# Self-attention of a decoder kernel: scores by 32-row tiles in four row groups, first projections a step earlier, masked queries on VectorE

## The edit

- The rows of the query and key projections are permuted, so that each quarter of 32 partitions holds two heads of either chunk. A score matmul reads the 32 partitions of its quarter alone, and the queries are masked for 2 heads instead of 8. Quarter j writes bank j; the four quarters alternate in the order of issue.
- VectorE makes the masked queries in one operation per chunk (add the bias, multiply with the scaled mask) straight from PSUM; the unmasked copy of the queries and GpSimd's operations are gone.
- All four causal-mask matmuls and all 16 score products stand together at the head of a step, ahead of everything else of TensorE in it. The order of the other work changes as the diff shows.
- The transpose of x, the first projections and the rotation work on sequence i+2 in step i, the second projections still on i+1. x has four buffers, and its transpose goes to another part of PSUM.
- The rotation's products take two operations of VectorE in place of six; the last scaling of the rows and the store of sequence i-1 move one step later.

```diff
-    x = [st.sb(f"x{k}", [ROWS, D]) for k in (0, 1)]
+    x = [st.sb(f"x{k}", [ROWS, D]) for k in range(4)]
...
-    hm = st.sb("hm", [P, HPC])
+    hm = st.sb("hm", [P, 2])
+    hms = st.sb("hms", [P, 2])
     pc = st.sb("pc", [P, 3, 2, ROWS])
     psn = st.sb("psn", [P, 3, 2, ROWS])
     rot = st.sb("rot", [P, 3, KC, ROWS])
-    qT = st.sb("qT", [P, KC, ROWS])
     kT = st.sb("kT", [P, KC, ROWS])
-    qm = st.sb("qm", [P, KC, HPC, ROWS])
+    qm = st.sb("qm", [P, KC, 2, ROWS])
...
+    in_prj = prj[:, :, :].rearrange("p w (c n) -> p w c n", c=KC)
+    xT_at = ps_p[:, 1, D:D + KC * ROWS]
...
-                if at.on(2):
+                if at.on(4):
                     need(sp, s["xb"], i + 1)
-                    need(sp, s["xT_ps"], i + 1)
-                    sp.dma_start(x[at.slot(2)][:, :], x_in[i + 2]).then_inc(x_landed[at.slot(2)], 16)
-                if at.on(-1):
-                    need(sp, s["xo"], i)
-                    sp.dma_start(x_out[i - 1], xo[at.slot(-1)][:, :]).then_inc(stored[at.slot(-1)], 16)
+                    sp.dma_start(x[at.slot(4)][:, :], x_in[i + 4]).then_inc(x_landed[at.slot(4)], 16)
+                if at.on(-2):
+                    need(sp, s["xo"], i - 1)
+                    sp.dma_start(x_out[i - 2], xo[at.slot(-2, 2)][:, :]).then_inc(stored[at.slot(-2, 2)], 16)
...
-            pipeline(sp, SEQS, 2, 1, 2, body)
+            pipeline(sp, SEQS, 4, 2, 4, body, ring=4)
...
+            pool.tensor_scalar(hms[:, :], hm[:, :], HD ** -0.5, None, ALU.mult).then_inc(s["hms"], 1)
             pool.wait_ge(s["zeros"], 6)
-            def body(i, half, par, pre, main, post):
-                if main:
-                    need(pool, x_landed[par], landed(half))
+            def body(at):
+                i = at.i
+                if at.on(-2):
+                    need(pool, s["ve"], i - 1)
+                    need(pool, s["xo"], i - 2)
+                    pool.tensor_tensor(rstd[:, :], ve[:, :], minus_half[0:ROWS, :], ALU.pow).then_inc(s["rstd"], 1)
+                if at.on(0):
+                    need(pool, x_landed[at.slot(0)], at.landed(0))
                     need(pool, s["y_sb"], i - 1)
-                    pool.tensor_tensor(xb[par][:, :], x[par][:, :], bo[0:ROWS, :], ALU.add).then_inc(s["xb"], 1)
-                if pre:
-                    need(pool, s["rope_mul"], i + 2)
-                    need(pool, s["v_ps"], i + 1)
+                    pool.tensor_tensor(xb[at.slot(0, 2)][:, :], x[at.slot(0)][:, :], bo[0:ROWS, :], ALU.add).then_inc(s["xb"], 1)
+                if at.on(2):
+                    need(pool, s["rope_mul"], i + 3)
+                    need(pool, s["v_ps"], i + 2)
                     pool.tensor_tensor(rot[:, :, 0, :], pc[:, :, 0, :], psn[:, :, 1, :], ALU.add)
                     pool.tensor_tensor(rot[:, :, 1, :], pc[:, :, 1, :], psn[:, :, 0, :], ALU.subtract).then_inc(s["rope"], 1)
-                    need(pool, s["q_sb"], i + 2)
-                    need(pool, scores[3], i + 1)
-                    for c in range(KC):
-                        done = pool.tensor_tensor(qm[:, c, :, :], qT[:, c, :].unsqueeze(1).to_broadcast([P, HPC, ROWS]),
-                                                  hm[:, :].unsqueeze(2).to_broadcast([P, HPC, ROWS]), ALU.mult)
-                        done.then_inc(s["qm"], 1)
-                if post:
-                    need(pool, s["ve"], i)
-                    need(pool, s["xo"], i - 1)
-                    pool.tensor_tensor(rstd[:, :], ve[:, :], minus_half[0:ROWS, :], ALU.pow).then_inc(s["rstd"], 1)
-            steps(pool, body)
+            pipeline(pool, SEQS, 2, 2, 4, body, ring=4)
...
-            def bank_scores(j, i):
-                if j % 2 == 0:
-                    need(pe, s["qm"], 2 * i + 1 + j // 2)
+            def all_scores(i):
+                need(pe, s["q_sb"], i + 1)
                 need(pe, s["k_sb"], i + 1)
-                need(pe, pt_sb[j], i)
-                pe.matmul(ps_s[0:ROWS, j, 0:4 * ROWS], identb[0:ROWS, 0:ROWS], causalb[:, :, :], start=True, stop=False)
+                for j in range(4):
+                    need(pe, pt_sb[j], i)
+                    pe.matmul(ps_s[0:ROWS, j, 0:4 * ROWS], identb[0:ROWS, 0:ROWS], causalb[:, :, :], start=True, stop=False)
                 for g in range(4):
-                    h = 4 * j + g
-                    done = pe.matmul(ps_s[0:ROWS, j, g * ROWS:(g + 1) * ROWS], qm[:, h // HPC, h % HPC, :],
-                                     kT[:, h // HPC, :], start=False, stop=g == 3)
-                done.then_inc(scores[j], 1)
+                    for j in range(4):
+                        done = pe.matmul(ps_s[0:ROWS, j, g * ROWS:(g + 1) * ROWS], qm[32 * j:32 * j + 32, g // 2, g % 2, :],
+                                         kT[32 * j:32 * j + 32, g // 2, :], start=False, stop=g == 3)
+                        if g == 3:
+                            done.then_inc(scores[j], 1)
             def bank_transposes(j, i):
...
+            def body(at):
+                i = at.i
+                if at.on(0):
+                    all_scores(i)
+                if at.on(-1):
                     need(pe, s["v_sb"], i)
                     need(pe, s["oT2_sb"], i - 1)
...
+                if at.on(2):
+                    need(pe, x_landed[at.slot(2)], at.landed(2))
+                    need(pe, s["rope_mul"], i + 2)
                     need(pe, s["v_sb"], i + 1)
+                        done = pe.transpose(xT_at[:, c * ROWS:(c + 1) * ROWS], x[at.slot(2)][:, c * P:(c + 1) * P], ident[0:ROWS, 0:ROWS])
+                    done.then_inc(s["xT_ps"], 1)
+                if at.on(1):
...
                     done.then_inc(s["qk_ps"], 1)
+                if at.on(-1):
+                    need(pe, s["oT_sb"], i)
+                    need(pe, s["y_sb"], i - 1)
+                    for j in range(4):
+                        done = pe.transpose(ps_o[0:ROWS, 1, j * P:(j + 1) * P], oT[:, j, :], ident[:, :])
+                    done.then_inc(s["otr_ps"], 1)
+                if at.on(0):
+                    bank_transposes(0, i)
+                if at.on(1):
+                    need(pe, s["xT_sb"], min(i + 3, SEQS) if isinstance(i, int) else i + 3)
                     for c in range(KC):
                         done = pe.matmul(ps_p[0:ROWS, 1, 0:D], rot[:, 2, c, :], w2[:, 2, c, :], start=c == 0, stop=c == KC - 1)
                     done.then_inc(s["v_ps"], 1)
+                if at.on(0):
+                    bank_transposes(1, i)
+                if at.on(-1):
+                    need(pe, s["o_sb"], i)
+                    for c in range(KC):
+                        done = pe.transpose(ps_o[:, 0, c * ROWS:(c + 1) * ROWS], o[:, c * P:(c + 1) * P], ident[0:ROWS, 0:ROWS])
+                    done.then_inc(s["oT2_ps"], 1)
+                if at.on(2):
+                    need(pe, s["xT_sb"], i + 3)
+                    need(pe, s["q_sb"], i + 2)
+                    need(pe, s["k_sb"], i + 2)
+                    need(pe, s["v_sb"], i + 2)
+                    for w in range(3):
+                        for m in range(KC):
+                            for c in range(KC):
+                                done = pe.matmul(prj[:, w, m * ROWS:(m + 1) * ROWS], w1[:, w, c, m * P:(m + 1) * P], xT[:, c, :],
+                                                 start=c == 0, stop=c == KC - 1)
+                    done.then_inc(s["prj1"], 1)
+                if at.on(0):
+                    bank_transposes(2, i)
                     bank_transposes(3, i)
+                if at.on(-1):
+                    need(pe, s["oT2_sb"], i)
+                    for c in range(KC):
+                        done = pe.matmul(ps_o[0:ROWS, 1, 0:D], oT2[:, c, :], wo[:, c, :], start=c == 0, stop=c == KC - 1)
+                    done.then_inc(s["y_ps"], 1)
+            pipeline(pe, SEQS, 2, 1, 4, body, ring=4)
...
+            def body(at):
+                i = at.i
+                if at.on(-1):
                     need(act, s["o_ps"], i)
                     need(act, s["otr_ps"], i - 1)
                     act.activation(oT[:, :, :], ps_o[:, 0, 0:4 * ROWS].rearrange("p (g n) -> p g n", g=4), ACT.Copy).then_inc(s["oT_sb"], 1)
+                if at.on(2):
+                    need(act, s["xT_ps"], i + 3)
+                    need(act, s["prj1"], i + 2)
+                    act.activation(xT[:, :, :], xT_at.rearrange("p (c n) -> p c n", c=KC), ACT.Copy).then_inc(s["xT_sb"], 1)
+                if at.on(0):
                     exponentials(0, i)
                     exponentials(1, i)
...
+            def body(at):
+                i = at.i
+                if at.on(0):
                     shift((0, 1), i)
+                if at.on(1):
+                    if isinstance(i, int) and i == -1:
+                        dve.wait_ge(s["w_in"], 112)
+                        dve.wait_ge(s["hms"], 1)
+                    need(dve, s["qk_ps"], i + 2)
+                    need(dve, scores[3], i + 1)
```

(107 more changed lines are left out.)

3 lines of the change are left out of this document (removed).

## What the kernel has to compute

```python
def _L0_attn_ref(x, wq, wk, wv, in_proj_w, in_proj_b, out_w, out_b):
    q = _rope(x @ wq.T)
    k = _rope(x @ wk.T)
    v = _rope(x @ wv.T)
    wqi, wki, wvi = jnp.split(in_proj_w, 3, axis=0)
    bqi, bki, bvi = jnp.split(in_proj_b, 3, axis=0)
    qh = (q @ wqi.T + bqi).reshape(b, m, h, hd)
    kh = (k @ wki.T + bki).reshape(b, m, h, hd)
    vh = (v @ wvi.T + bvi).reshape(b, m, h, hd)
    scores = jnp.einsum('bqhd,bkhd->bhqk', qh, kh) / jnp.sqrt(jnp.float32(hd))
    scores = jnp.where(causal, scores, jnp.float32(-jnp.inf))
    attn = jax.nn.softmax(scores, axis=-1)
    o = jnp.einsum('bhqk,bkhd->bqhd', attn, vh).reshape(b, m, d)
    return o @ out_w.T + out_b
```

## Where the time went without the edit

| what | value |
|---|---|
| median of 3 runs | 1661.0 us (1657.27 to 1663.48) |
| profiled execution, its own time | 1654.6 us |
| its span | 1652.9 us |
| PE busy | 1333.8 us (81%), 11474 instructions |
| PEld busy | 1134.4 us (69%) |
| DVE busy | 979.9 us (59%) |
| ACT busy | 605.4 us (37%) |
| POOL busy | 853.7 us (52%) |
| self-attention stage | about the first 240 us |

### Its profile

One profiled execution on the slowest core, in us unless ns is written; L12 is line 12 of the kernel. 1 busy time (PEld: TensorE's weight loads), 2 busy tenths in 40 slices (PEclk: granted clock), 3 DMA queues, 4 the chain that ended last, 5 costly groups with the idle time before them and its releaser, 6 DMA issues. The chain is left out here.

```text
span 1652.9 us, 37761 instructions
## 1 busy us (share of the span) xinstructions
PE 1333.8 (81%) x11474; PEld 1134.4 (69%) x11475; DVE 979.9 (59%) x3206; ACT 605.4 (37%) x1397; POOL 853.7 (52%) x876
## 2 busy tenths in 40 slices
PE   7999967899998529999999689589989994289930
PEld 6999955788887427878788578469878893156620
DVE  3666654577887444333343378467888893265546
ACT  2343422554553222222222189335444442033310
POOL 3444437677774352676750155566776743112246
PEclk9999986999999759999999899689999997589975
DMA  3000006766766152222200142377666641912223
GB/s 122 17 15 15 15 21 179 181 178 175 184 164 188 33 227 102 102 102 102 102 25 25 31 122 63 90 210 190 179 183 164 171 122 40 373 55 76 78 82 105
DMA packets 123771, 190.30 MB, mean 115 GB/s; under 512 B 36738, under 2 KB 108282, under 8 KB 121082
## 3 DMA queue, kind: packets, MB, share of 16 engines
q1 hardware_dynamic: 102046, 103.82, 21.9%
q10 hardware_dynamic: 12016, 48.18, 10.6%
q0 software_dynamic: 9584, 36.74, 6.4%
HBM read 133.99 MB, written 57.80 MB: 116 GB/s over the span
## 5 line engine op out<-in xcount | busy, mean ns | idle before, releaser
L1041 ACT ACTIVATE xa_pT<-xa_ps_t 121x400 f32<-121x400 f32 (+1 forms) x384 | 180.5, 504 | 195.4 <-PE xa_ps_t L884 190.7
L884 PE MATMUL xa_ps_t<-xa_qs,xa_ks 112*121 112x200 f32 (+1 forms) x768 | 155.9, 308 | 13.7 <-POOL xa_qs L786 11.6
L865 PE MATMUL xa_ps_s<-xa_ks,xa_qs 96*100 96x362 f32 x512 | 136.3, 348 | 25.0 <-DMA xa_qs<-qd 14.2
L786 POOL TENSOR_TENSOR xa_qs<-xa_nzT,xa_w_pick 16x800 fp32r<-16x800 f32 x64 | 98.4, 1537 | 105.6 <-ACT xa_nzT L1029 68.0
L884 PEld LDWEIGHTS xa_ps_t<-xa_qs,xa_ks 112*121 112x121 f32 (+1 forms) x768 | 127.7, 188 | 25.9 <-issue 8.4
L1099 DVE TENSOR_REDUCE xa_nmx<-xa_ps_s 100x2 f32<-100x722 f32 x128 | 115.0, 905 | 41.4 <-PE xa_ps_s L865 40.8
L1107 DVE CUSTOM_DVE_ANT_0 xa_junk<-xa_ps_s,xa_mb 100x361 bf16<-100x361 f32 x256 | 125.4, 529 | 13.9 <-issue 13.7
L1682 DVE TENSOR_TENSOR ff_h<-ff_ps_u,ff_rg 128x512 f32<-128x512 f32 x64 | 44.3, 692 | 117.3 <-PE ff_ps_u L1600 74.6
L1630 PE MATMUL ff_ps_y<-w_split,ff_hT_hi 128*128 x256 | 98.4, 418 | 6.9 <-DVE ff_hT_lo L1686 5.2
L845 POOL DMA_INDIRECT xs<-xa_xo,r_slot x64 | 65.7, 1026 | 69.4 <-DVE r_slot L1200 57.7
L2083 POOL TENSOR_TENSOR ff_rstd<-ff_ve,ff_minus_half 128x1 f32<-128x1 f32 x40 | 30.4, 759 | 135.9 <-DVE ff_ve L2189 135.9
(11 more groups left out here) (316 smaller groups left out, 3914.0 us busy)
## 6 DMA issues: line engine op xcount, KB each, us to landing
xa_ks<-kd ACTq DMA_DIRECT2D x192, 181.0 KB, 3.9
kd<-xa_kp SPq DMA_DIRECT2D x64, 362.0 KB, 3.5
w_raw<-in_ff_w POOLq DMA_DIRECT2D x4, 3072.0 KB, 10.3
xa_ctx<-in_ctxT SPq DMA_DIRECT2D x32, 361.0 KB, 4.3
xa_qs<-qd SPq DMA_DIRECT2D x192, 50.0 KB, 2.2
ff_x<-xs SPq DMA_DIRECT2D x72, 128.0 KB, 2.0
w_first<-in_ff_w POOLq DMA_DIRECT2D x3, 3072.0 KB, 11.1
ys<-ff_y SPq DMA_DIRECT2D x72, 128.0 KB, 1.7
```

The lines of the kernel that those rows point to most:

```text
L786: pool.tensor_tensor(qs[k][rows, h, :, :, :].rearrange("p r g n -> p (r g) n"), nzT[h][rows, :].unsqueeze(1).to_broadcast([ONES, 8, ROWS]) ...
L865: done = pe.matmul(ps_s[0:ROWS, 2 * (p % 2) + r, 0:KEYS_EVEN], qs[at.slot(1)][0:PACK, p // 4, r, p % 4, :], ks[k][0:PACK, p, :], start=Tru ...
L884: done = pe.matmul(ps_t[0:kn, u % 2, g * 2 * ROWS:(g + 1) * 2 * ROWS], ks[k][0:PACK + ONES, 2 * t + g, k0:k0 + kn], qs[at.slot(0)][0:PACK ...
L1041: act.activation(pT[at.slot(0, 2)][0:kn, 4 * t:4 * t + 4, c, :], ps_t[0:kn, u % 2, 0:QUAD].rearrange("p (h n) -> p h n", h=4), ACT.Exp).th ...
```

## A guess before measuring

TensorE was taken to bound the self-attention stage: 1.9 us less over about 14 full steps gives 27 us, filling and draining give back 3 us, likeliest sum -24 us. Predicted 1637 us, range 1624 to 1661.

## Measured

Faster: a run takes 1.5% less time than it did.

The changed kernel takes 1634.1 us (median of 4 runs, 1632.21 to 1637.18), against 1660.98 us before (median of 4, 1657.27 to 1663.48): 26.9 us less, a ratio of 0.9845 with a 95% interval of 0.9826 to 0.9863. The forecast was 1637 us. The profiled execution took 1632.41 us, with a span of 1630.7 us; that of the kernel before has 1652.9 us, 22.2 us more.

The account below looks back on a forecast made before the run.

Parts of the forecast that it names:

- TensorE bounds the stage: Self-attention stage: TensorE, busy 39.77 of 40 us at full clock, is the bound; only shortening its step counts.
- Row groups overlap: Score products of 16 heads: if row groups overlap, they fall from 3.5 to about 0.9 us a step.
- a chain of dependent work in the step: Inside the step: maxima and subtractions on VectorE, exponential, transposes and copy nearly bind once TensorE's work is about 10.6 us.
- The forecast step: Self-attention stage: a step of 11.1 to 11.5 us, 1.9 us less.
- The strongest doubt: Score products: loads of the 100-column weights might not overlap across row groups; scores then stay near 3 us a step.
- The projections fill TensorE while the softmax runs: Inside the step: projections occupy TensorE while the softmax chain runs until the banks are free; no separate size given.
- GpSimd's masking was off the path: Query masks on GpSimd, 2 x 1.52 us a step: removal is worth nothing in itself and only makes room.
- Filling and draining cost 3 us together: Ends of the self-attention stage: the deeper pipeline starts the scores later and gives back an estimated 3 us.
- the forecast 27 us in 14: Self-attention stage: 1.9 us less a step over about 14 full steps gives 27 us.
- The forecast was 24: Whole change: the likeliest sum, leaning to overlap of row groups, is -24 us.
- Nothing behind the barrier changes: Work behind the barrier: no change in time.
- The way to slower: Row groups don't overlap, scores block unhidden before softmax, chain exceeds step by 0.3 us, longer fill: 1670 us; slower 0.08.

## Review

### Why the prediction came out right, and which of its terms were off

The main cause: TensorE is the bound of the self-attention stage, its step fell from 13.23 to 11.21 us because the score products of four row groups run at once, and the first projections and rotation of a step sooner let it use that time. Neither half gains anything by itself. The new order with products over 128 rows took 1662.3 us and the row groups in the old order 1662.8 us, where the kernel before took 1659.3 us beside them; both together took 1634.1 us beside its 1661.0 us.

**TensorE bounds the stage: right.** It was busy 39.77 of 40 us before and is busy 39.73 of 40 us after.

**Row groups overlap: right; the size per step came out right by luck, as two errors offset each other.** The prediction took the scores from 3.5 to about 0.9 us. The after term held: 32 instructions in 0.96 us. The before term was counted from blocks of eight that each show 0.87 us; but such a block's last stretch lies under the next instructions. With all 32 over 128 rows in one block they took 2.99 us. So the saving is 2.03 us, not 2.6 us, and it explains the step: 13.14 us with full rows in the new order, 11.21 us with row groups, 1.93 us less. The other error: a chain of dependent work in the step (softmax, transposes, copy) was to hold it above TensorE's own work, for which 10.6 us was expected. It takes nothing, as TensorE has no idle time left; its own work is 11.2 us. The forecast step, 11.1 to 11.5 us, was met. The overlap itself was tested by letting the instructions of one group follow each other: the block went to 2.26 us, the step to 12.50 us and the kernel to 1655.7 us, a ratio of 0.9967 [0.9947, 0.9986] where the change has 0.9845. By the step, alternation is worth 1.29 of the 2.02 us. What is left in series is overlap too: nine of those 32 instructions start 4 to 6 ns after another, and inside one row group the starts lie 88 to 89 ns apart, as over 128 rows. With the groups alternating, four start within 20 ns and the next four some 88 ns after them. Each group also writes its own PSUM bank, but a change of bank alone brings no overlap: over 128 rows the block changes its bank every eight instructions, and its starts stay 85 to 90 ns apart.

The Trainium skill, TensorEngine Tiling, section Key Properties, says that different tiles can load weights and multiply in parallel. The trace agrees: it has 32 loads of 100 columns in 0.80 us, where over 128 rows they took 2.99 us. The strongest doubt was that these loads would queue up. By the rule of the Trainium skill, TensorE: Matmul & The Clock Gate, section LDWEIGHTS (columns divided by 1.2, in ns), one such load takes 83 ns, an estimate that would make 2.7 us of 32 loads in series; 0.80 us was measured, so they overlap.

**The projections fill TensorE while the softmax runs: right, and decisive.** In the old order the second projections need the rotation of the same step. With the row groups put there alone, TensorE's busy time fell to 35.36 of 40 us, but it stood idle 1.43 us a step in front of the second projections, and the step stayed at 13.15 us. When these projections read a rotation made a step earlier, with all work the same, the step was 11.72 us and the kernel took 1638.2 us. The prediction's sum gave the whole gain to the scores and didn't name this wait as the thing that the reordering removes.

**GpSimd's masking was off the path: right.** With GpSimd making the 2-head masks again the changed kernel took 1633.2 us, ratio 0.9851 against 0.9845. These masks take GpSimd 0.52 us per chunk. The 8-head ones of 1.52 us weren't tried in a step of 11.2 us; in the 13.14 us step of the new order over 128 rows GpSimd made them, and TensorE waited for nothing.

**Filling and draining cost 3 us together: wrong in both parts, which nearly offset each other.** The first value product starts 6.5 us later (40.55 against 34.05 us). Part of it is the clock: in the profiled execution, after TensorE had stood idle for 1.76 and 1.37 us between 12 and 16 us, the granted clock was 0.50, the level of 1.2 GHz, from 16 to 32 us, where the kernel before had 0.50 from 16 to 20 and 0.78 from 20 to 24 us. In the profile of the kernel whose masks GpSimd makes, the clock was 1.00 all through that stretch, and the value product started at 38.41 us; about 4.4 us remain for the deeper pipeline, and a little more if the low clock of the kernel before is counted. First to last value product shrank from 195.2 to 163.8 us, by 31.4 us: 26.0 us in the first 13 steps, against the forecast 27 us in 14, and 5.4 us in the last two, where the projections of later sequences have fallen out. So filling alone cost twice the 3 us, and draining, which the forecast took as a cost, gave most of that back. The sum, 31.4 - 6.5 = 24.9 us, is close to the 25.2 us by which the stage's last scaling starts earlier. The forecast was 24; that it came so near is in part luck.

**Nothing behind the barrier changes: not quite, in the profiled executions.** From the stage's last scaling to the end lie 1415.9 us before and 1418.8 us after, so their spans differ by 22.2 us where the stage gained 25.2 us. With the groups in series it was 1425.1 us, with the new order over 128 rows 1421.6 us and with row groups in the old order 1424.3 us. In the last two the stage's last scaling stands at 237.2 and 238.1 us, nearly where it was before (237.0 us), so most of the 3 us that they took longer lies behind the stage. The mean granted clock of a whole execution was 0.901 to 0.906 in 24 runs of the kernel before and 0.894 to 0.898 in the four of the changed kernel, which fits; what lowers it wasn't tested, and there is one profiled execution of each kernel. The 26.9 us are between medians, and single runs of one kernel lie some 5 us apart.

**The way to slower** needed row groups that don't overlap. Even the groups in series stayed below the time of before, and full rows in the new order, all scores in one block ahead of the softmax, cost only 0.29% (0.10% to 0.48%), most of it behind the stage.

### What to carry to other kernels

When a full engine is relieved, ask what it will wait for next: shortening its work by 2 us a step was worth nothing until a dependency of the same step was moved to the step before, and moving it was worth nothing while the engine was full. Products that contract over few rows should be spread over row groups and alternate between them. Each group wrote its own PSUM bank here; a shared bank wasn't tried. To size a block of matmuls, take the distance between starts, or one long block, and not the sum of short blocks with their tails.

### What the runs showed of the hardware

- A product over 32 rows is not shorter in a stream than one over 128 rows; the gain of row groups is overlap alone. Between starts lie 85 to 90 ns over 128 rows and 88 to 89 ns inside one row group (after the first gap). With four groups alternating, four instructions start 6 to 7 ns apart, and each next four start 88 to 89 ns after the four before. With the groups in series nine of 32 start 4 to 6 ns after another. The Trainium skill, TensorE: Matmul & The Clock Gate, section Why this matters for your kernels, holds that a single matmul over 32 rows takes as long as one over 128 rows and that the gain comes from tiles that run at once; the trace agrees.
- Going from full-array causal masks to row groups costs little: the scores start 0.68 us after the masks with full rows (102.07 - 101.39) and 0.77 us with row groups (106.90 - 106.13), 0.09 us more. A second delay follows the first four scores: the next start comes 0.15 us after them, where later it is 0.07 us. The Trainium skill, TensorEngine Tiling, section Key Properties, says that changing the tiling mode drains TensorE; that fits such a cost, 0.17 us in all on the way in.
- VectorE's scaling of the rows took 0.71 us when it ran beside a GpSimd operation on 100x256 elements, and takes 0.41 us now that it stands elsewhere in the step. The first line is of before, with GpSimd's beside it; the second fence is of after. In the kernel before, 14 of the 16 scalings ran beside 0.56 to 0.66 us of that operation and took 0.71 to 0.82 us; the two that didn't took 0.41 us, as all 16 do now. TensorE had no wait for it in 80 to 180 us of either kernel.

```profile
129.09 0.72 POOL L312 TENSOR_TENSOR sa_xb<-sa_x,sa_bo 100x256 f32<-100x256 f32 x1
129.26 0.71 DVE L559 TENSOR_SCALAR sa_xo<-sa_y,sa_mv,sa_rstd 100x256 f32<-100x256 f32 x1 [2.64 <-POOL sa_rstd L329]
```

```profile
103.54 0.41 DVE L531 TENSOR_SCALAR sa_xo<-sa_y,sa_mv,sa_rstd 100x256 f32<-100x256 f32 x1
```
